# First weights in smaller blocks on a second queue, and the first two rows of a product taken together

## The diff under test

The first rows of `w0` come in other pieces. Of rows 0 and 1 the first 128 columns are loaded by themselves, in layer 0 from ScalarE's queue and in layer 1 from SyncE's as the rest (before: 512 columns of row 0, and the whole of row 1). The second tile of `ext` is loaded and split in three column blocks, as the first already is. The high and low splits follow the same pieces. TensorE takes rows 0 and 1 alternately for the first four tiles, tile by tile, and then the last four tiles of row 0 and of row 1; before it took three tiles of row 0, three of row 1, and then five of each. The semaphore counts follow. VectorE's `first` is changed in the same way as ScalarE's.

```diff
@@ -227,6 +227,11 @@
         def by_tile(v):
             return v.rearrange("p (k b r) -> p k b r", k=KT, b=BATCH)
+        def w0_starts(eng, l):
+            eng.dma_start(w0_raw[:, 0, 1, 0:P], w0[l, k_of(0), :, 0:P]).then_inc(S["d_w0h"], 16)
+            eng.dma_start(w0_raw[:, 1, 1, 0:P], w0[l, k_of(1), :, 0:P]).then_inc(S["d_w1h"], 16)
         block = ctx.enter_context(nc.Block())
@@ -244,15 +249,19 @@
                     sp.wait_ge(S["r21_done"], KH * (g + 1))
                     for m in range(2):
                         sp.wait_ge(d_c12[m], 16 * (g + 1))
-                for ob, (o, n) in enumerate(OB):
-                    sp.dma_start(e_raw[:, 0, 1, o:o + n], ext[l, 0:P, o:o + n]).then_inc(d_ep[ob], 16)
-                    if ob == 0:
-                        if l:
-                            sp.wait_ge(S["pe_m"], done_at(g, W7, KH - 1))
-                        sp.dma_start(w0_raw[:, 0, 1, 0:HALF], w0[l, k_of(0), :, 0:HALF]).then_inc(S["d_w0h"], 16)
-                load_e(l, 1)
-                sp.dma_start(w0_raw[:, 1, 1, :], w0[l, k_of(1)]).then_inc(d_w0[1], 16)
-                sp.dma_start(w0_raw[:, 0, 1, HALF:D], w0[l, k_of(0), :, HALF:D]).then_inc(d_w0[0], 16)
+                def pieces(i):
+                    for ob, (o, n) in enumerate(OB):
+                        k = E_ORDER[i]
+                        sp.dma_start(e_raw[:, k, 1, o:o + n],
+                                     ext[l, k * P:(k + 1) * P, o:o + n]).then_inc(d_ep[i * NOB + ob], 16)
+                pieces(0)
+                if l:
+                    sp.wait_ge(S["pe_m"], done_at(g, W7, KH - 1))
+                    w0_starts(sp, l)
+                sp.dma_start(w0_raw[:, 0, 1, P:D], w0[l, k_of(0), :, P:D]).then_inc(d_w0[0], 16)
+                pieces(1)
+                sp.dma_start(w0_raw[:, 1, 1, P:D], w0[l, k_of(1), :, P:D]).then_inc(d_w0[1], 16)
                 if l:
                     sp.wait_ge(S["pe_m"], done_at(g, W3, KH - 1))
@@ -471,28 +480,24 @@
                                      start=True, stop=True).then_inc(S["pe_bias"], 1)
             def fold(l):
-                pe.wait_ge(S["w0h_lo"], l + 1)
-                if l:
-                    pe.wait_ge(S["out_done"], 16 * (SUPER * l - 1) + 14)
-                for r, part in ((0, range(3)), (1, range(3)), (0, range(3, KT)), (1, range(3, KT))):
-                    if r == 1 and part[0] == 0:
+                for r, i in [(r, i) for i in range(4) for r in range(2)] + [(r, i) for r in range(2) for i in range(4, KT)]:
+                    k = E_ORDER[i]
+                    if i == 0:
+                        pe.wait_ge(S["w0h_lo"], 2 * l + r + 1)
                         if l:
-                            pe.wait_ge(S["out_done"], 16 * SUPER * l)
-                        pe.wait_ge(S["w0_lo"], RT * l + 1)
-                    for i in part:
-                        k = E_ORDER[i]
-                        if r == 0 and i >= 1:
-                            pe.wait_ge(S["e_lo"], (KT - 1) * l + i)
-                        if r == 0 and i == 2:
-                            pe.wait_ge(S["w0_lo"], RT * l + 2)
-                        for ob in range(NOB):
-                            if r == 0 and i == 0:
-                                pe.wait_ge(S["ep_lo"], NOB * l + ob + 1)
-                            last = fold_unit(r, k, ob, i == 0, i == KT - 1)
-                            if i == KT - 1:
-                                last.then_inc(S["pe_unit"], 1)
+                            pe.wait_ge(S["out_done"], 16 * (SUPER * l - 1) + (14, 16)[r])
+                    elif i == 1:
+                        pe.wait_ge(S["w0_lo"], RT * l + r + 1)
+                    elif r == 0:
+                        pe.wait_ge(S["e_lo"], (KT - 2) * l + i - 1)
+                    for ob in range(NOB):
+                        if i < 2 and r == 0:
+                            pe.wait_ge(S["ep_lo"], 2 * NOB * l + i * NOB + ob + 1)
+                        last = fold_unit(r, k, ob, i == 0, i == KT - 1)
+                        if i == KT - 1:
+                            last.then_inc(S["pe_unit"], 1)
                 for r in range(2, KT):
                     pe.wait_ge(S["w0_lo"], RT * l + r + 1)
                     for ob in range(NOB):
@@ -662,19 +667,32 @@
                 nc.scalar.copy(e_hl[:, k, 0, :], e_raw[:, k, 1, :]).then_inc(S["e_hi"], 1)
             def first(l):
-                o, n = OB[0]
-                act.wait_ge(d_ep[0], 16 * (l + 1))
-                nc.scalar.copy(e_hl[:, 0, 0, o:o + n], e_raw[:, 0, 1, o:o + n]).then_inc(S["ep_hi"], 1)
-                act.wait_ge(S["d_w0h"], 16 * (l + 1))
-                nc.scalar.copy(w0_hl[:, 0, 0, 0:HALF], w0_raw[:, 0, 1, 0:HALF]).then_inc(S["w0h_hi"], 1)
-                for ob, (o, n) in enumerate(OB):
-                    if ob:
-                        act.wait_ge(d_ep[ob], 16 * (l + 1))
-                        nc.scalar.copy(e_hl[:, 0, 0, o:o + n], e_raw[:, 0, 1, o:o + n]).then_inc(S["ep_hi"], 1)
-                e_split(l, 1)
-                w0_split(l, 1, 16 * KH * l + 16)
-                act.wait_ge(d_w0[0], 16 * KH * l + 16)
-                nc.scalar.copy(w0_hl[:, 0, 0, HALF:D], w0_raw[:, 0, 1, HALF:D]).then_inc(S["w0_hi"], 1)
+                def piece(i, ob):
+                    k, (o, n) = E_ORDER[i], OB[ob]
+                    act.wait_ge(d_ep[i * NOB + ob], 16 * (l + 1))
+                    nc.scalar.copy(e_hl[:, k, 0, o:o + n], e_raw[:, k, 1, o:o + n]).then_inc(S["ep_hi"], 1)
+                def start(r):
+                    act.wait_ge(S[("d_w0h", "d_w1h")[r]], 16 * (l + 1))
+                    nc.scalar.copy(w0_hl[:, r, 0, 0:P], w0_raw[:, r, 1, 0:P]).then_inc(S["w0h_hi"], 1)
+                def rest_of(r):
+                    act.wait_ge(d_w0[r], 16 * KH * l + 16)
+                    nc.scalar.copy(w0_hl[:, r, 0, P:D], w0_raw[:, r, 1, P:D]).then_inc(S["w0_hi"], 1)
+                if l:
+                    piece(0, 0)
+                    start(0)
+                else:
+                    start(0)
+                    piece(0, 0)
+                piece(0, 1)
+                piece(0, 2)
+                start(1)
+                rest_of(0)
+                for ob in range(NOB):
+                    piece(1, ob)
+                rest_of(1)
             def rest(l):
                 for k in E_ORDER[2:]:
@@ -795,6 +813,7 @@
                 act.wait_ge(x_lo[T3], KH * g + m + 1)
                 nc.scalar.copy(w57[:, m, :], ps[:, BANK_C12[m], :]).then_inc(S["w5_done"], 1)
+            w0_starts(act, 0)
             first(0)
             rest(0)
             for l in range(LAYERS):
```

More of the change, by code:

```diff
@@ L90, in fused_layers @@
         sem_names = (
-            "d_ids d_const d_w0h d_w0a d_w0b d_lb d_adapt_a d_b d_scale d_b0 d_b1 d_bw d_bias_rows "
+            "d_ids d_const d_w0h d_w1h d_w0a d_w0b d_lb d_adapt_a d_b d_scale d_b0 d_b1 d_bw d_bias_rows "
             "w0h_hi w0h_lo w0_hi w0_lo ep_hi ep_lo e_hi e_lo lb_hi lb_lo acc_zero acc_half acc_done "
@@ L108, in fused_layers @@
         d_e = [ctx.enter_context(nc.semaphore(f"d_e{k}")) for k in range(KT)]
-        d_ep = [ctx.enter_context(nc.semaphore(f"d_ep{i}")) for i in range(NOB)]
+        d_ep = [ctx.enter_context(nc.semaphore(f"d_ep{i}")) for i in range(2 * NOB)]
         d_x = [ctx.enter_context(nc.semaphore(f"d_x{i}")) for i in range(2 * KT)]
@@ L895, in e_split, with piece, start, rest_of @@
                 k = E_ORDER[i]
-                dve.wait_ge(S["e_hi"], (KT - 1) * l + i)
+                dve.wait_ge(S["e_hi"], (KT - 2) * l + i - 1)
                 sub(e_hl[:, k, 1, :], e_raw[:, k, 1, :], e_hl[:, k, 0, :].bitcast(f32)).then_inc(S["e_lo"], 1)
             def first(l):
[L900 to L916, removed]
+                def piece(i, ob):
+                    k, (o, n) = E_ORDER[i], OB[ob]
+                    dve.wait_ge(S["ep_hi"], 2 * NOB * l + i * NOB + ob + 1)
+                    sub(e_hl[:, k, 1, o:o + n], e_raw[:, k, 1, o:o + n],
+                        e_hl[:, k, 0, o:o + n].bitcast(f32)).then_inc(S["ep_lo"], 1)
+                def start(r):
+                    dve.wait_ge(S["w0h_hi"], 2 * l + r + 1)
+                    sub(w0_hl[:, r, 1, 0:P], w0_raw[:, r, 1, 0:P],
+                        w0_hl[:, r, 0, 0:P].bitcast(f32)).then_inc(S["w0h_lo"], 1)
+                def rest_of(r):
+                    dve.wait_ge(S["w0_hi"], RT * l + r + 1)
+                    sub(w0_hl[:, r, 1, P:D], w0_raw[:, r, 1, P:D],
+                        w0_hl[:, r, 0, P:D].bitcast(f32)).then_inc(S["w0_lo"], 1)
+                if l:
+                    piece(0, 0)
+                    start(0)
+                else:
+                    start(0)
+                    piece(0, 0)
+                piece(0, 1)
+                piece(0, 2)
+                start(1)
+                rest_of(0)
+                for ob in range(NOB):
+                    piece(1, ob)
+                rest_of(1)
             def rest(l):
@@ L1082, in _ @@
```

(6 more changed lines are left out.)

## The computation

```python
# x (8, 256, 1024); per layer l:
base  = einsum('bsi,oi->bso', x, weight) + bias                 # cond, 1024 x 1024
y     = base + scale * einsum(einsum(x, A[adapter]), B[adapter]) # rank 16
out   = y @ W_base.T + b_base + top-2 LoRA experts of y          # 8 experts, rank 16, and a router
x     = x + out
```

## Where the time went without the edit

| | before |
|---|---|
| median of 3 runs | 724.78 us (723.92 to 725.96) |
| profiled execution, its own time | 724.43 us |
| its span in the profile | 722.8 us |
| mean granted TensorE clock | 0.988 |
| TensorE matmuls busy | 696.6 us, 96% of the span |
| VectorE busy | 416.4 us, 58% |
| ScalarE busy | 218.1 us, 30% |
| GpSimd busy | 265.1 us, 37% |
| DMA | 148.15 MB, mean 205 GB/s |

### One profiled run, no edit

One profiled execution on the slowest core, in us unless ns is written; L12 is line 12 of the kernel. 1 busy time (PEld: TensorE's weight loads), 2 busy tenths in 40 slices (PEclk: granted clock), 3 DMA queues, 4 the chain that ended last, 5 costly groups with the idle time before them and its releaser, 6 DMA issues.

```text
span 722.8 us, 9229 instructions
## 1 busy us (share of the span) xinstructions
PE 696.6 (96%) x3332; PEld 603.3 (83%) x3332; DVE 416.4 (58%) x660; ACT 218.1 (30%) x391; POOL 265.1 (37%) x214
## 2 busy tenths in 40 slices
PE   5999999959999999999999999998799999999998
PEld 5999998748888887888899999987588887788886
DVE  6475596767645465741474485695783354674423
ACT  6243243524122043210324244352442111441200
POOL 0364033233292242283125344023236535033820
PEclk9999999989999999999999999999899999999999
DMA  8254764992689842657742754598746888326633
GB/s 325 60 188 135 236 228 147 348 330 105 205 248 330 285 145 88 202 162 229 269 174 74 261 185 133 180 327 269 272 167 206 290 279 273 116 90 205 203 114 116
DMA packets 74626, 148.15 MB, mean 205 GB/s; under 512 B 8404, under 2 KB 37972, under 8 KB 74582
## 3 DMA queue, kind: packets, MB, share of 16 engines
q1 hardware_dynamic: 73046, 145.47, 60.7%
q0 software_dynamic: 1536, 2.10, 1.0%
HBM read 98.42 MB, written 47.32 MB: 202 GB/s over the span
## 4 chain that ended last, share of the span: by engine, by line
PE 83%; SPq 6%; DMA 4%; DVE 4%; issue 1%; ACT 1%; ACTq 0%
PE ps L455 25%; PE ps L456 25%; PE ps L457 25%; PE ps L530 4%; PE ps L579 2%; DMA w_raw<-in_w 2%; DVE f_hl L884 2%; SPq L293 2%; DMA bwr_scratch<-bwr 1%; DMA e_raw<-in_ext 1%; SPq L333 1%; SPq L326 1%; SPq L314 1%; PE ps L561 1%; PE ps L551 1%
## 5 line engine op out<-in xcount | busy, mean ns | idle before, releaser
L455 PE MATMUL ps<-x_hl,a_hl 128*128 128x512 f32 x448 | 176.3, 394 | 2.0 <-DMA a_hl<-form_scratch 1.9
L456 PE MATMUL ps<-x_hl,a_hl 128*128 128x512 f32 x448 | 175.1, 391 | 0.0
L457 PE MATMUL ps<-x_hl,a_hl 128*128 128x512 f32 x448 | 175.0, 391 | 0.0
L455 PE MATMUL ps<-e_hl,w_hl 128*128 128x388 f32 (+1 forms) x432 | 148.5, 344 | 8.7 <-DVE w_hl L884 7.3
L456 PE MATMUL ps<-e_hl,w_hl 128*128 128x388 f32 (+1 forms) x432 | 147.4, 341 | 0.0
L457 PE MATMUL ps<-e_hl,w_hl 128*128 128x388 f32 (+1 forms) x432 | 147.4, 341 | 0.0
L455 PEld LDWEIGHTS ps<-x_hl,a_hl 128*128 128x128 f32 x448 | 84.5, 189 | 20.0 <-DMA a_hl<-form_scratch 2.2
L457 PEld LDWEIGHTS ps<-x_hl,a_hl 128*128 128x128 f32 x448 | 84.5, 189 | 17.9
L456 PEld LDWEIGHTS ps<-x_hl,a_hl 128*128 128x128 f32 x448 | 84.5, 189 | 17.4
L455 PEld LDWEIGHTS ps<-e_hl,w_hl 128*128 128x128 f32 x432 | 82.1, 190 | 11.7 <-DVE w_hl L884 7.9
L456 PEld LDWEIGHTS ps<-e_hl,w_hl 128*128 128x128 f32 x432 | 82.3, 191 | 0.1
(11 more groups left out here) (109 smaller groups left out, 989.2 us busy)
## 6 DMA issues: line engine op xcount, KB each, us to landing
a_hl<-form_scratch SPq DMA_DIRECT2D x112, 512.0 KB, 4.3
form_scratch<-f_hl SPq DMA_DIRECT2D x56, 512.0 KB, 5.7
x_raw<-in_xT SPq DMA_DIRECT2D x32, 256.0 KB, 5.9
x_raw<-x_scratch SPq DMA_DIRECT2D x32, 256.0 KB, 6.1
e_raw<-in_ext SPq DMA_DIRECT2D x14, 580.0 KB, 9.0
w_raw<-in_w SPq DMA_DIRECT2D x14, 512.0 KB, 3.7
x_scratch<-x_raw SPq DMA_DIRECT2D x16, 256.0 KB, 2.8
out_T<-x_raw SPq DMA_DIRECT2D x16, 256.0 KB, 3.0
```

The source lines that it names most:

```text
L455: nc.tensor.matmul(dst, w_hi, m_hi, start=start, stop=False, skip_group_check=again)
L456: nc.tensor.matmul(dst, w_hi, m_lo, start=False, stop=False, skip_group_check=again)
L457: return nc.tensor.matmul(dst, w_lo, m_hi, start=False, stop=stop, skip_group_check=again)
```

## Measured

Run time went down by 0.64%.

The changed kernel takes 720.64 us (median of 7 runs, 719.01 to 722.64), the kernel before 724.78 us (7 runs, 722.66 to 726.64). The ratio is 0.9936, with a 95% interval of 0.9914 to 0.9958: faster by 0.6%, some 4 us. The ratios in this document are the measured ones on record; they are not the plain quotient of the two medians, which is 0.9943 here, and differ from it by less than their intervals are wide.

What follows compares the result with a forecast made beforehand. It took TensorE to be held by supply at layer 0's start, the third tile's wait limiting the gain: 724.8 - 3.8 (first 36 products) + 0.2 (extra small instructions) = 721.2 us, range 719.8 to 723.4.

Steps and rivals of the forecast that it cites:

- Third tile not sooner: Layer 0 start: the third extension tile comes no sooner, the bytes ahead being the same; its split still ends near 14.1 us.
- Gain ahead of the third tile: Layer 0's first 36 products: done by about 14.2 us instead of about 18.0, a gain of 3.8 us.
- Start of TensorE: Layer 0: with first weights of 128 columns on another queue, TensorE starts at about 4.9 us instead of 6.13.
- The wait for the third tile: Layer 0: TensorE waits again for the third tile, split near 14.1 us, which limits the gain to 3.8 us.
- The clock: Layer 0's first 36 products: 15 or 20 slow ones allowed, the rest at 0.18 us each.
- The forecast's other outcome: Late rise of the clock: 1 to 2 us less gain; called more likely than the 727 us ending, no chance of its own.
- The gain carries to the end: After layer 0's third tile: later tiles are ahead of TensorE, later stages move with the fold's end, keeping the 3.8 us.
- Layer 1: Layer 1's fold starts without a wait, so no gain there; 0.2 us allowed for the extra small instructions.
- The strongest outcome against the forecast: End of layer 0's products: smaller ScalarE and VectorE instructions delay evictions and TensorE, about 727 us; slower had chance 0.04.
- The queue: Layer 0: the first 128 weight columns, on another queue, were part of the start at about 4.9 us; no separate size.

## Afterwards

### Why the prediction was right

The main cause of the outcome: in the changed kernel TensorE has products to make while the third `ext` tile of layer 0 is on its way. 35 products, not 18, have started before that tile's low part is ready at 14.11 us (the 36th follows at 14.17), and the 37th starts at 14.35 us instead of 18.11, 3.76 us sooner. With the change in layer 0 alone the ratio to before was 0.9948 (0.9931 to 0.9966), with it in layer 1 alone 0.9996 (0.9980 to 1.0012). It takes both halves of the change: the small pieces with the old order gave 0.9994 (0.9971 to 1.0018), as TensorE then waited 1.12 and 1.19 us for the second and third tile; the new order with the old loads gave 1.0010 (0.9991 to 1.0029), as it waited 3.03 us for row 1, which was split whole. Which of the small pieces matters beyond row 1's first block was not tested.

Point by point:

- Third tile not sooner: its low part was predicted at about 14.1 us as before. It was ready at 14.11. The reason given, that the bytes ahead of it are the same, is not the whole: with both first blocks of weights issued from SyncE's queue, the same bytes but two issues more ahead of it, it was ready at 14.99 us in the one execution traced.
- Gain ahead of the third tile: predicted 3.8 us, measured 3.76. Its end points were forecast as 18.0 and 14.2 us, and were 18.11 and 14.35. That is one pair of executions. With layer 0 as before the 37th product started at 18.11 and 17.52 us in two executions, with layer 0 as changed up to there at 14.35, 14.41 and 15.01 us in three, so on average the gain is 3.2 us.
- Start of TensorE: predicted at about 4.9 us, measured 5.40. This step missed. The weights' first block was landed and rounded by 4.15 us, but ScalarE then rounded the first `ext` block, which it had taken first in the kernel before, until 4.66 and VectorE took until 5.25 for its low part. An early start was worth little anyway: it is 5.49 and 5.59 us in two other executions with the loads of before, so most of the 0.73 us between the two profiles is scatter of the first load, and with the old order a start at 5.48 us changed nothing.
- The wait for the third tile was to come back and limit the gain: this step missed as well. TensorE's own work ended after the tile was ready: the 36th product starts at 14.17 and the 37th follows at 14.35 without a wait. The late start (0.5 us), and 0.4 us more at the first, the seventh and the eighth product, took up what few slow products (15) had left of room. That the sum held to 0.04 us is partly luck: the two limits, TensorE's own work and the tile, happen to lie 0.2 us apart, and the pair of profiles happens to lie 0.5 us above the average gain.
- The clock: 15 to 20 products at the 1.2 GHz level were allowed for, and 15 were counted, against 22 before. The Trainium skill, "TensorE: Matmul & The Clock Gate", Part 1 on the clock gate, gives columns divided by 1.2 GHz as the distance of starts at the low level, which for 388 columns is 323 ns, an estimate by that page. The 0.32 us of the traces agree. I had not seen that the clock is a term of the gain on its own account: 7 products fewer at the low level, 1.05 of the 3.76 us. The forecast's other outcome, a late rise of the clock worth 1 to 2 us less gain, did not come in full in any trace with the gain: at worst, with the change in layer 0 alone, 19 products were slow and the 37th started at 15.01 us, 0.66 us later.
- The gain carries to the end: right within the scatter. The two medians are 4.1 us apart, and the interval of the ratio is 3.0 to 6.2 us of gain (724.78 times 0.0042 and 0.0086). On the way 0.64 us were given back at the fifth row's weights, whose load was issued 3.94 us sooner but took 7.80 us instead of 6.97; no term of the sum stood for this. Eight profiled executions, four with the gain and four without, put 3.0 us at the start of layer 1's fold. What is above that in the medians can't be told from scatter, as executions of one kernel differ by 3 to 6 us.
- Layer 1: predicted to give nothing, with 0.2 us for the extra small instructions. The strongest outcome against the forecast was that these, put into the end of layer 0's products, delay TensorE by more than the start gives back (727 us). With the change there alone 725.87 us were measured, against 725.13, and the interval of the ratio ends at 1.0012: neither a gain nor a cost stands clear of it, and a cost over 0.9 us is excluded.
- The queue: I had given ScalarE's queue a part in the earlier start. With both first blocks back on SyncE's queue TensorE started at 5.01 us, and the time was 722.26 us with a ratio of 0.9956 (0.9933 to 0.9979), which overlaps the changed kernel's. What the second queue did give is issue time, as SyncE reached the third tile's load at 4.87 and not 5.59 us. The Trainium skill, "DMA: Bandwidth & Descriptors", section "Issuing engines are not separate DMA queues", says that SyncE's and ScalarE's transfers run on the same 16 DMA engines, and that another issuer saves only issue time. The traces agree: an issue of the first blocks takes 0.40 to 0.46 us, and the DMA engines are shown busy for 0.95 to 1.07 of their time from 4 to 14 us before and after.

### What to carry to other kernels

When a stage starts on data that arrive one tile after another, ask how much work can be done on the tiles that are already there, and order the work so that it covers the next tile's landing; an earlier first instruction by itself only lengthens the next wait. Cut the operands in the pieces that this order needs first: the order without the pieces, or the pieces without the order, gave nothing here. Compare the time at which a fixed number of products is done, not the time of the first one.

### What the runs showed of the hardware

- The rate at which products start stayed at the 1.2 GHz level longer when TensorE had stopped early on. In the four kernels with a stop of over 1 us behind the ninth product, it rose 8.9 to 12.2 us after the first product, with 19 to 28 products at the low rate: with stops of 1.12 and 1.19 us at 17.6 us (start at 5.48, 28 products), with one of 3.03 us at 17.6 us (start at 5.49, 26 products), with 1.42 us in the kernel before at 15.6 us (start at 6.13, 22 products), and with 1.31 us and two shorter ones, the change in layer 1 alone, at 14.5 us (start at 5.59, 19 products). In the four without such a stop it rose 5.2 to 6.2 us after the first product, with 14 to 19 products: in the changed kernel at 10.6 us (start at 5.40, 15 products), with the first blocks on SyncE's queue at 10.5 us in spite of a stop of 0.54 us (start at 5.01, 14 products), with the change in layer 0 alone at 12.0 us (start at 5.77, 19 products). So a stop at the start cost more than its own length, on average 8 more products at 0.15 us, 1.1 us. This is one execution for each kernel, and 19 products stand on both sides, so the size for one kernel can't be foretold from it. The granted clock in the profile's stretches reads 1.00 through all of it.
- The same first instructions start TensorE at 5.49, 5.59 and 6.13 us in three executions. A difference of half a microsecond at the start between two profiles says nothing about a change.
